# Two transformer layers on one core: plain fp32 matmuls in place of split fp32r products

## The edit

Activations and weights are kept in plain fp32 (`XT`, `q`, `k`, `wqkv`, `wo`, `router`, `wg`, `wu`, `wd`, and the experts' weights as they come from memory), and each product is one fp32 matmul per 128 rows of contraction. All operations that made high and low parts go. Only the routing product `sel x WT` stays fp32r; its selection matrices are loaded once (`select`), not with each pair's weights. In a step of the experts the routing weight is copied from PSUM by ScalarE and multiplied with the gate on GpSimd. The ring of expert weights has six places instead of three, freed by the down product.

```diff
# stage_project and Attention.pe: q, k, v and the scores, likewise Heads._project, _output, _logits
-                mms = [(q[:, kc, ts], kk[:, kc, ks]) for kc in range(2)
-                       for q, kk in ((self.qh, self.kh), (self.qh, self.kl), (self.ql, self.kh))]
-                for i, (l, r) in enumerate(mms):
-                    mm = pe.matmul(self.p_s[t % 2][:, 512 * half_:512 * half_ + 512], l, r,
-                                   start=i == 0, stop=i == len(mms) - 1)
+                for kc in range(2):
+                    mm = pe.matmul(self.p_s[t % 2][:, 512 * half_:512 * half_ + 512], self.q[:, kc, ts], self.kk[:, kc, ks],
+                                   start=kc == 0, stop=kc == 1)
...
# FeedForward.pe_gates, pe_down
-            mms = [(w[:, kc, P * i:P * i + P], x[:, kc, 512 * ch:512 * ch + 512]) for kc in range(2) for x in (self.XH, self.XL)]
-            for j, (l, r) in enumerate(mms):
-                mm = pe.matmul(dst[:], l, r, start=j == 0, stop=j == len(mms) - 1)
+            for kc in range(2):
+                mm = pe.matmul(dst[:], w[:, kc, P * i:P * i + P], self.XT[:, kc, 512 * ch:512 * ch + 512],
+                               start=kc == 0, stop=kc == 1)
...
-        if m < self.SPLIT:
-            pe.wait_ge(self.il_ready, m + 1)
-            parts = (self.ih, self.il)
-        else:
-            pe.wait_ge(self.inter_ready, m + 1)
-            parts = (self.inter,)
+        pe.wait_ge(self.inter_ready, m + 1)
...
# experts: ScalarE, GpSimd, VectorE, TensorE
-                    split_down(n + 1)
-                    split_gates(n + 2)
-                    act.wait_ge(inter_ready, n + 1)
...
-                    nc.scalar.copy(ih[:, n % 2, :], inter[:, n % 2, :]).then_inc(ih_ready, 1)
+                    act.wait_ge(w_ready, n + 1)
+                    nc.scalar.copy(spread_w[:, n % 2, :], p_w[:]).then_inc(w_copied, 1)
...
+                    nc.gpsimd.tensor_tensor(weighted[:, n % 2, :], gated[:, n % 2, :], spread_w[:, n % 2, :],
+                                            ALU.mult).then_inc(weighted_ready, 1)
...
-                    nc.vector.tensor_tensor(weighted[:], gated[:, i, :], p_w[:], ALU.mult).then_inc(weighted_ready, 1)
...
-                    nc.vector.tensor_tensor(inter[:, i, :], weighted[:], p_u[:], ALU.mult).then_inc(inter_ready, 1)
+                    nc.vector.tensor_tensor(inter[:, i, :], weighted[:, i, :], p_u[:], ALU.mult).then_inc(inter_ready, 1)
...
-                        mms = [(wt, x, kc) for kc in range(2) for wt, x in ((guh, XH), (guh, XL), (gul, XH))]
-                        for m, (wt, x, kc) in enumerate(mms):
-                            mm = pe.matmul(dst[:], wt[:, i, 256 * kc + o:256 * kc + o + P], x[:, kc, s], start=m == 0, stop=m == 5)
+                        for kc in range(2):
+                            mm = pe.matmul(dst[:], w[:, i, 256 * kc + o:256 * kc + o + P], XT[:, kc, s], start=kc == 0, stop=kc == 1)
...
-                        for m, (wt, x) in enumerate(((dh, ih), (dh, il), (dl, ih))):
-                            mm = pe.matmul(p_y[hc][:], wt[:, i, P * hc:P * hc + P], x[:, i, :],
-                                           start=p == 0 and m == 0, stop=p == STEPS - 1 and m == 2)
+                        mm = pe.matmul(p_y[hc][:], w[:, n % RING, 512 + P * hc:512 + P * hc + P], inter[:, n % 2, :],
+                                       start=p == 0, stop=p == STEPS - 1)
```

More of the change, by code:

```diff
@@ L99, in load_weights @@
             sp.dma_start(x[:], d[name]).then_inc(self.i8_in, 16)
+        for x, name in ((self.wqkv, "l1_wqkv"), (self.wo, "l1_wo"), (self.router, "router")):
+            sp.dma_start(x[:], d[name].rearrange("(c p) n -> p c n", p=P)).then_inc(self.w_in, 16)
     def angles(self, dve, link):
@@ L128, in act, with stage_project @@
     def act(self, act, i):
[L130 to L149, removed]
+        if i >= self.PIECES:
             return
         if i == 0:
[L153 to L159, removed]
-        else:
-            lo, f, hi = self.wl[:, i - 2], self.wf[:, i - 2], self.wh[:, i - 2]
-        nc.vector.tensor_tensor(lo, f, hi.bitcast(F32), ALU.subtract).then_inc(self.lo_ready, 1)
-def stage_project(k, d, prepare, XH, XL, X, ident, half, half_set, qh, ql, kh, kl, V):
+            act.wait_ge(self.i8_in, 80)
+        x, x8 = ((self.wg, self.wg8), (self.wu, self.wu8), (self.wd, self.wd8))[i // 2]
+        n = x.shape[1] // 2
+        s = slice(n * (i % 2), n * (i % 2) + n)
+        self.nc.scalar.copy(x[:, s], x8[:, s].bitcast(I8)).then_inc(self.cast, 1)
+def stage_project(k, d, prepare, XT, X, ident, half, half_set, q, kk, V):
     nc = k.nc
@@ L183, in stage_project @@
         v_chain = k.sem("v_chain1")
[L184 to L188, removed]
+        bias_in = k.sem("bias_in", c)
+        rows_in = k.sem("rows_in", c)
         qk_done = k.sem("qk_done", c)
         v_done = k.sem("v_done", c)
-        qk_hi = k.sem("qk_hi", c)
-        qk_lo = k.sem("qk_lo", c)
+        q_out = k.sem("q_out", c)
+        k_out = k.sem("k_out", c)
         v_out = k.sem("v_out", c)
@@ L197, in _ @@
             def _(sp):
-                w, xt = (d[name].rearrange("(c p) n -> p c n", p=P) for name in ("wqkv", "xT"))
+                wt, xt = (d[name].rearrange("(c p) n -> p c n", p=P) for name in ("wqkv", "xT"))
                 for ch in range(NCH):
                     if ch < 2:
-                        sp.dma_start(wf[:, :, W_PARTS[ch]], w[:, :, W_PARTS[ch]]).then_inc(w_in[ch], 16)
+                        sp.dma_start(w[:, :, W_PARTS[ch]], wt[:, :, W_PARTS[ch]]).then_inc(w_in[ch], 16)
@@ L209, in _ @@
-                sp.wait_ge(misc_in, 64)
+                    sp.dma_start(XT[:, :, s], xt[:, :, s]).then_inc(x_in[ch], 16)
+                    if ch == 1:
+                        sp.dma_start(bqk[:], d["bqk"]).then_inc(bias_in, 16)
+                        sp.dma_start(bvb[:], d["bv"].partition_broadcast(P)).then_inc(bias_in, 16)
+                        prepare.load_positions(sp)
+                sp.dma_start(ident[:], d["ident"]).then_inc(rows_in, 16)
+                sp.dma_start(X[:], d["x"].rearrange("(t p) n -> p t n", p=P)).then_inc(rows_in, 16)
@@ L211, in _ @@
+                sp.wait_ge(rows_in, 32)
             @block.scalar
             def _(act):
+                act.wait_ge(bias_in, 32)
                 for ch in range(NCH):
[L215 to L220, removed]
@@ L221, in _ @@
-                prepare.sines(act)
[L222 to L228, removed]
+                    for o in range(2):
+                        act.wait_ge(qk_done, 4 * ch + o + 1)
+                        nc.scalar.activation(q[:, o, 512 * ch:512 * ch + 512], ps[o][:], ACT.Identity,
+                                             bias=bqk[:, o:o + 1]).then_inc(q_out, 1)
@@ L232, in _ @@
                 nc.vector.memset(half[:], -0.5).then_inc(half_set, 1)
+                prepare.angles(dve, chained(dve, v_chain))
+                dve.wait_ge(bias_in, 32)
                 for ch in range(NCH):
[L234 to L252, removed]
+                    for o in range(2):
+                        dve.wait_ge(qk_done, 4 * ch + 2 + o + 1)
+                        nc.vector.tensor_scalar(kk[:, o, 512 * ch:512 * ch + 512], ps[2 + o][:], bqk[:, 2 + o:3 + o], None,
+                                                ALU.add).then_inc(k_out, 1)
                     for j in range(TPC):
@@ L260, in _ @@
                 for ch in range(NCH):
-                    pe.wait_ge(x_split, ch + 1)
+                    pe.wait_ge(x_in[ch], 16)
                     s = slice(512 * ch, 512 * ch + 512)
                     for j in range(4):
-                        n, which, o = 4 * ch + j, j // 2, j % 2
+                        which, o = j // 2, j % 2
                         if ch == 0 and j in (0, 2):
-                            pe.wait_ge(w_split, which + 1)
+                            pe.wait_ge(w_in[which], 16)
                         col = slice(H * which + P * o, H * which + P * o + P)
[L268 to L271, removed]
-                        for i, (l, r) in enumerate(mms):
-                            mm = pe.matmul(ps[n % 4][:], l, r, start=i == 0, stop=i == len(mms) - 1)
+                        if ch:
+                            pe.wait_ge((q_out, k_out)[which], 2 * (ch - 1) + o + 1)
+                        for kc in range(KC):
+                            mm = pe.matmul(ps[j][:], w[:, kc, col], XT[:, kc, s], start=kc == 0, stop=kc == KC - 1)
                         mm.then_inc(qk_done, 1)
@@ L279, in _ @@
                         ts = slice(P * t, P * t + P)
-                        mms = [(x[:, kc, ts], w[:, kc, 2 * H:3 * H]) for kc in range(KC)
-                               for x, w in ((XH, wh), (XL, wh), (XH, wl))]
-                        for i, (l, r) in enumerate(mms):
-                            mm = pe.matmul(ps[4 + t % 4][:, 0:H], l, r, start=i == 0, stop=i == len(mms) - 1)
+                        for kc in range(KC):
```

(127 more changed lines are left out.)

205 lines of the change are left out of this document (45 added, 160 removed).

## The computation

```python
x = layernorm(x + L0_attention(x))      # x: 2 x 1024 x 256, one head of 256, softmax without a scale
x = layernorm(x + L0_ffn(x))            # int8 weights, 256 -> 1024 -> 256, silu(gate) * up
x = layernorm(x + L1_attention(x))      # per token: q, k, v as 16 heads of 16, rope, softmax over the HEADS of the token
x = layernorm(x + L1_ffn(x))            # 64 experts, top 8 of a router, and one shared expert

# L1_ffn: every expert is computed for every token and weighted (W is 0 outside the top 8)
gu = einsum('nh,eih->nei', x, gu_w); gate, up = gu[..., :64], gu[..., 64:]
out = einsum('nei,ehi->nh', silu(gate) * up * W[:, :, None], dp_w)
out = out + sigmoid(x @ sh_gate1_w.T) * shared_expert(x)
```

## Baseline

| | us |
|---|---|
| median of 3 executions (lowest, highest) | 1226.54 (1223.88, 1246.98) |
| span of the profiled execution | 1226.3 |
| TensorE busy (matmuls) | 1003.2 (82%) |
| VectorE busy | 910.7 (74%) |
| GpSimd busy | 634.3 (52%) |
| ScalarE busy | 460.2 (38%) |

### Profiler output for the unedited kernel

How to read it: one execution, slowest core, us unless ns; L and a number is a source line. 1 busy time by engine, 2 the same in 40 slices (tenths; PEclk the granted TensorE clock), 3 DMA queues, 4 the chain that set the end, 5 groups by cost and what they waited for, 6 DMA issues and landing times.

```text
span 1226.3 us, 13999 instructions
## 1 busy us (share of the span) xinstructions
PE 1003.2 (82%) x4268; PEld 767.7 (63%) x4268; DVE 910.7 (74%) x1265; ACT 460.2 (38%) x968; POOL 634.3 (52%) x506
## 2 busy tenths in 40 slices
PE   5999999985633258988979778897879999999996
PEld 4888877753322146766757557675667777767774
DVE  5555444699999988898897988889786556555555
ACT  4323334232110024534535343453534445444442
POOL 0011125476476556786865876686665444443442
PEclk8999999999855569999989898998999999999998
DMA  5200000000000012222212121221223223333230
GB/s 169 64 1 1 1 12 34 2 0 1 0 1 0 1 32 73 91 64 72 91 60 63 67 87 60 74 90 60 73 72 99 90 91 95 101 104 95 91 92 31
DMA packets 28361, 70.65 MB, mean 58 GB/s; under 512 B 4480, under 2 KB 9856, under 8 KB 28288
## 3 DMA queue, kind: packets, MB, share of 16 engines
q1 hardware_dynamic: 28288, 69.76, 18.2%
HBM read 67.65 MB, written 2.10 MB: 57 GB/s over the span
## 4 chain that ended last, share of the span: by engine, by line
PE 37%; DVE 32%; issue 11%; ACT 9%; POOL 6%; ACTq 0%; DVEq 0%; POOLq 0%
PE bank L1435 13%; DVE sb_il L1343 9%; PE bank L1410 9%; PE attention_o L402 4%; ACT sb_ih L1268 3%; PE attention_s L375 3%; DVE sb_pv L1075 3%; ACT sb_guh L1240 3%; DVE sb_pv L1072 2%; DVE sb_X L318 2%; DVE sb_pv L1076 2%; DVE sb_score L1044 2%; PE bank L533 1%; ACT sb_sel L1239 1%; POOL sb_prod L965 1%
## 5 line engine op out<-in xcount | busy, mean ns | idle before, releaser
L1343 DVE TENSOR_TENSOR sb_il<-sb_inter,sb_ih 128x512 fp32r<-128x512 f32 x132 | 172.9, 1310 | 147.9 <-ACT sb_ih L1268 147.3
L1287 POOL TENSOR_TENSOR sb_dl<-sb_w_experts,sb_dh 128x256 fp32r<-128x256 f32 x132 | 111.7, 846 | 285.4 <-ACT sb_dh L1232 284.2
L1410 PE MATMUL bank<-sb_XH,sb_guh 128*128 128x512 f32 x528 | 218.7, 414 | 16.1 <-POOL sb_gul L1295 11.6
L1410 PE MATMUL bank<-sb_XH,sb_gul 128*128 128x512 f32 x528 | 213.5, 404 | 0.0
L1410 PE MATMUL bank<-sb_XL,sb_guh 128*128 128x512 f32 x528 | 213.4, 404 | 0.0
L1232 ACT CAST sb_dh<-sb_w_experts 128x256 fp32r<-128x256 f32 x132 | 53.6, 406 | 339.8 <-PE bank L1435 339.8
L1295 POOL TENSOR_TENSOR sb_gul<-sb_w_experts,sb_guh 128x512 fp32r<-128x512 f32 x132 | 178.0, 1348 | 0.0
L1435 PE MATMUL bank<-sb_ih,sb_dh 128*128 128x512 f32 x264 | 112.7, 427 | 36.9 <-DVE sb_il L1343 36.7
L965 POOL TENSOR_TENSOR sb_prod<-sb_rope 128x1024 f32<-128x1024 f32 x48 | 126.8, 2653 | 18.5 <-DVE sb_rope L1032 16.6
L1410 PEld LDWEIGHTS bank<-sb_XH,sb_guh 128*128 128x128 f32 x528 | 102.9, 195 | 45.0 <-POOL sb_gul L1295 14.0
L1410 PEld LDWEIGHTS bank<-sb_XH,sb_gul 128*128 128x128 f32 x528 | 103.0, 195 | 24.1
(11 more groups left out here) (209 smaller groups left out, 2025.8 us busy)
## 6 DMA issues: line engine op xcount, KB each, us to landing
sb_w_experts<-in_experts SPq DMA_DIRECT2D x132, 448.0 KB, 3.2
sb_xf<-in_xT SPq DMA_DIRECT2D x4, 512.0 KB, 7.1
sb_X<-in_x SPq DMA_DIRECT2D x1, 2048.0 KB, 13.6
out<-sb_y_experts SPq DMA_DIRECT2D x8, 256.0 KB, 2.2
sb_l_wf<-in_l_wqkv SPq DMA_DIRECT2D x1, 768.0 KB, 4.7
sb_wf<-in_wqkv SPq DMA_DIRECT2D x1, 512.0 KB, 5.7
sb_wf<-in_wqkv SPq DMA_DIRECT2D x1, 256.0 KB, 2.8
sb_l_wof<-in_l_wo SPq DMA_DIRECT2D x1, 256.0 KB, 4.6
```

What stands on the lines that cost most here:

```text
L1287: nc.gpsimd.tensor_tensor(dl[:, n % 2], w[:, n % RING, 512:768], dh[:, n % 2].bitcast(F32), ALU.subtract).then_inc(dl_ready, 1)
L1343: nc.vector.tensor_tensor(il[:, i, :], inter[:, i, :], ih[:, i, :].bitcast(F32), ALU.subtract).then_inc(il_ready, 1)
L1410: mm = pe.matmul(dst[:], wt[:, i, 256 * kc + o:256 * kc + o + P], x[:, kc, s], start=m == 0, stop=m == 5)
```

## Timing with the edit

Change in run time: +3.2%.

| | before | changed |
|---|---|---|
| median of 4 executions, us (lowest, highest) | 1234.01 (1223.88, 1246.98) | 1270.08 (1268.05, 1270.64) |
| ratio to before, 95% interval | | 1.0323 [1.0242, 1.0405] |
| the profiled execution: its time; its span | span 1226.3 | 1270.25; 1268.5 |
| mean granted TensorE clock | 0.925 | 0.954 |

The changed kernel is 3.2% slower. The ratios in this document are formed of fast executions alone, and the kernel before scatters by 23 us over its four, so they are not the ratios of the medians shown. The page of the changed kernel: busy time, share and instructions of each engine; busy tenths in 40 slices of 31.7 us; the chain that ended last by engine.

The account below looks back on a forecast made before the run. TensorE was taken as the bound, or close to it, in the stages touched most. The sum was 1226 + 15 (experts) + 42 (feed-forward) + 11 (attention) - 4 (stretch before the experts) = 1290 us, range 1252 to 1325.

Parts of the forecast that it names:

- The price of a product: TensorE, per 512-column product: plain fp32 0.86 us, three fp32r parts 0.69 us, two parts 0.46 us; 0.17 or 0.40 us added.
- Feed-forward, +42 us: Feed-forward: fp32 gate, up and down products add 62 us of TensorE time, about 22 us of it absorbed by idle time; +42 us.
- Experts, +15 us: Experts: TensorE needs about 760 us without waits, against some 755 us before; with some waits left, +15 us.
- Attention, +11 us: TensorE-bound attention: scores go from 2.8 to 3.4 us in each of 16 tiles; +11 us.
- The rest of the first heads, -4 us: The VectorE-bound stretch before the experts gets shorter; -4 us.
- The way to the other side: Relieved VectorE shortens the heads' stretches, experts run at their TensorE floor, lead of the heads shrinks by 20 us; about 1245 us.

## Review

### Why the prediction was right

The forecast was slower, 1290 us with 1252 to 1325; measured were 1270.08 us, ratio 1.0323 [1.0242, 1.0405]. The main cause is TensorE's time in the int8 feed-forward. There an exact product needed only two fp32r parts, 0.46 us, and a plain fp32 product takes 0.86 us. That stage accounts for 38 of the 42 us between the two traces; attention (+8) and the experts (+8) are balanced by the stretch before the experts (-11) and the projection (-1). With the feed-forward's products alone made plain fp32, and all else as before, the stage went from 165.4 to 199.9 us, and the kernel took 1270.79 us against 1229.13 us. The 34.5 us of the stage are the cause shown; the rest of that kernel's loss lies in the experts, whose code was unchanged, and is not explained.

The way of the sum held; its size did not quite: it forecast 64 us more, and there were 42 us by the traces and 36 us by the medians. The feed-forward and the experts, first of the kernel before and then of the changed one (busy us of PE, PEld, DVE, ACT, POOL; then the clock):

```profile
162.90:328.30 165.40, 138.52 (x550) 95.12 (x548) 123.67 (x177) 51.42 (x82) 89.46 (x69) 0.97 0.03 9
447.20:1215.30 768.10, 678.03 (x2822) 517.25 (x2820) 583.74 (x758) 336.52 (x755) 457.95 (x359) 0.96 0.25 79
```

```profile
169.20:372.80 203.60, 195.75 (x527) 94.41 (x525) 115.51 (x168) 46.90 (x72) 71.35 (x55) 0.97 0.06 22
481.10:1257.50 776.40, 763.22 (x1956) 359.45 (x1954) 296.99 (x476) 192.09 (x365) 324.94 (x230) 0.99 0.22 66
```

Point by point:

- **The price of a product.** 0.86 us for 512 columns in plain fp32, 0.23 us for one fp32r part: held. A step of the experts was forecast at 5.39 us of TensorE and measured at 5.38 us. The Trainium skill, page "FP8 and Floating Point Precision", section "TensorE Precision Notes", says that true fp32 takes four passes through the array; as an estimate from that, a product would take 4 x 0.23 = 0.92 us. The trace is near it: 0.86 / 0.23 = 3.7, shown as two records of 0.43 us.
- **Feed-forward, +42 us: 38 measured** (165.4 to 203.6 us). The step was TensorE's added 62 us less the 22 us that it had idle while VectorE was 90% busy (which makes 40, not 42). Over the stage TensorE's busy time rose by 57.2 us (138.52 to 195.75) and its idle time fell by 19.0 us (26.9 to 7.9): the mechanism as forecast.
- **Experts, +15 us: 8 measured** (768.1 to 776.4 us). The step was that VectorE's and GpSimd's relief is real but TensorE takes the room. Leaving out the low parts at the same matmuls made the kernel 112 us faster (1116.74 us); making the experts alone plain fp32, with the same relief of VectorE and GpSimd, left it where it was (1228.04 us, ratio 1.0026 [0.9994, 1.0059]). The fp32 matmuls cost 111 us there and no more than the splits did. TensorE's floor was forecast at 760 us, 50 of them an estimate, and some 10 us of waits were added; measured are 763.2 us busy and 13.2 us idle. What made the term too large was its base: the 760 us for all 132 steps were set against the 755 us from the first to the last routing matmul, and the whole stage had taken 768.1 us.
- **Attention, +11 us: 7.6 measured** (111.8 to 119.4 us); TensorE was full before (79.25 of 80 us) and is full now (80.00), so waits do not explain the difference. A tile came round in 7.50 us before (its product with V starts at 121.76 us, the next at 129.26) and in 7.98 us now (125.81 and 133.79): 0.48 us more, where the sum had 0.68 us for the scores. In the kernel before, the plain fp32 transposes behind the scores started 0.38 us after the last fp32r score instead of 0.23 us, and two of them took 0.28 us instead of 0.22 us. These 0.2 us at the change of format, gone now, were not in the sum.
- **The rest of the first heads, -4 us: -10.6 measured** (118.9 to 108.3 us). Together with the experts it is the most mis-sized term, 13 of the 22 us between the forecast's +64 and the trace's +42; every term lay on the same side. The stretch stayed at 118.4 to 118.9 us in all three kernels that kept the heads' own three-part products, so what shortened it came with the rest of the change. VectorE was busy for 113.1 of the 118.9 us before and for 105.4 of the 108.3 us now: most of the gain is VectorE's own work that fell away. No run tried these operations alone.
- **The way to the other side**, VectorE's relief shortening the heads' stretches to 1245 us in all, happened in part: the lead of the heads shrank by 11 us instead of 20, and the experts came within 13.2 us of TensorE's floor, but that floor lies near the time before.
- **The moved multiply** was left out of the sum. That was right: back on VectorE it gave 1267.17 us, 2.9 us from 1270.08 us. With TensorE holding the step, 84 us of VectorE's time more and 155 us of GpSimd's less changed little: 7.2 us of TensorE's waits for the inner tile in the experts went.

One thing the sum did not contain: TensorE's granted clock. Between 500 and 900 us it was 0.92 to 0.97 before, where the engine kept waiting; a mean between the two levels, 1.2 and 2.4 GHz, means that part of the time ran at the lower one. With TensorE waiting little it is 0.97 to 1.00 between 530 and 1030 us of the changed kernel: 1.00 in the windows without a wait, 0.97 and 0.98 in the two where the engine still waited. Windows of the kernel before, then of the changed one (the column before the last two is the clock):

```profile
600.00:700.00 100.00, 81.17 (x325) 61.61 (x325) 88.78 (x121) 41.63 (x91) 66.11 (x49) 0.92 0.21 67
700.00:800.00 100.00, 85.08 (x349) 65.69 (x349) 88.21 (x106) 41.17 (x91) 69.28 (x48) 0.93 0.24 75
```

```profile
630.00:730.00 100.00, 91.23 (x235) 42.69 (x234) 50.49 (x89) 25.72 (x49) 52.36 (x37) 0.97 0.19 56
730.00:830.00 100.00, 100.00 (x267) 48.81 (x266) 55.23 (x79) 26.64 (x51) 55.70 (x35) 1.00 0.24 73
```

In the first two rows TensorE is idle for 15 to 19 of 100 us. More than that was to be had: when the experts' low parts were left out of the kernel before, its experts took 109 us less, 67 us of TensorE's idle time (90.1 to 23.3) and 42 us of its busy time for as many matmuls (678.0 to 635.9), at a mean clock of 0.98 instead of 0.96. How much of the 42 us the clock gave is not separated.

### What to carry to other kernels

Price a change of number format per product and per stage, in the trace's own spacing of back-to-back matmuls: here plain fp32 cost 0.86 us against 0.69 us for three fp32r parts and 0.46 us for two, so it was a draw in the experts, where three parts had been needed and the splits had held the steps, a small loss in attention, where three parts had been needed but TensorE was full already, and a plain loss where two had been enough. Freeing an engine brings only what the next bound leaves: 112 us were to be had from the experts' splits, and the new matmuls took 111 of them. Mixing the formats by stage, two fp32r parts where one operand is exact and plain fp32 elsewhere, avoids the loss, but no run shows a gain from it: with the experts alone in plain fp32 and the feed-forward left in two parts, the kernel took 1228.04 us against 1229.13 us. The changed kernel with the feed-forward put back was not run.

### What the runs showed of the hardware

A VectorE instruction with two inputs in SBUF can wait inside its own record for GpSimd. In the kernel before (timeline: start, us, engine):

```profile
518.69 1.37 DVE L1343 TENSOR_TENSOR sb_il<-sb_inter,sb_ih 128x512 fp32r<-128x512 f32 x1
519.47 3.42 POOL L971 TENSOR_TENSOR sb_pv<-sb_v_heads,sb_prob_heads 128x1536 f32<-128x1536 f32 x1
519.99 3.44 DVE L1075 TENSOR_TENSOR sb_pv<-sb_pv 128x512 f32<-128x512 f32 x1
```

The addition of line 1075 took 3.44 us beside GpSimd's multiplication and ended at 523.43 us, 0.54 us after it; the shortest of its kind took 0.66 us. Over 520 to 900 us its median fell from 3.43 us (8 of them) to 1.47 us in the changed kernel (7 of them), where GpSimd no longer splits weights but multiplies, and to 0.68 us (7 of them) in the kernel with the experts alone in plain fp32, where GpSimd does neither. The Trainium skill, page "SBUF — State Buffer", section "Who interferes with whom", says that such a VectorE instruction and a GpSimd instruction that reads SBUF exclude each other through a shared port, whichever starts second waiting for the other's end; the trace agrees, with 0.54 us between the two ends. So VectorE's busy time in the kernel before was partly waiting for GpSimd. How much of the 112 us that the splits cost was of this kind the runs do not separate.
